# The first tile's front taken out of the turns of every batch

## The edit

In all batches the first tile's front, with the layer norm of the second tile, leaves the turns. For the first batch it stands in the setup: x and W_qkv are loaded first, GpSimd no longer clears qrows (VectorE does, in two halves, through a 32-bit view) and clears v1 after the constants, and the scaling of the projections is done at the start of turn 1. For a later batch the front stands between the steps of the old batch's last output. Helpers with the old code in them (ternary_weights, constants, key_constants, scale_projections, total, turn_ternary, projection_norms) are left out below.

```diff
 # SyncE: x tiles 0 and 1, then W_qkv, then W_tern and alpha, then the other weights
-            (W_tern, alpha -> w_small; W_qkv and 16 others -> w_all; then load(0, t))
+            for t in range(W): load(0, t)
+            sp.dma_start(wqkv[:], ...).then_inc(s["w_front"], 16)
+            (W_tern, alpha -> w_small; the 16 others -> w_all)
 # GpSimd, setup
-            g.memset(v1[:], 0.0).then_inc(s["filled"], 1)
-            for i in range(2):
-                g.memset(qrows[:, i * TILES // 2:(i + 1) * TILES // 2, :, :, :], 0.0).then_inc(s["filled"], 1)
...
-            pool.wait_ge(s["w_all"], 16 * LOADS)
-            pool.wait_ge(s["odd_even"], 1)
-            pool.wait_ge(s["ratio"], 1)
-            g.tensor_tensor(ratio[:, 1:2], ratio[:, 0:1], quarter[:, 0:1], ALU.pow).then_inc(s["root"], 1)
...
+                if b == 0:
+                    scale_x(0)
+                    scale_x(1)
+                    g.memset(v1[:], 0.0).then_inc(s["v1_zero"], 1)
+                    pool.wait_ge(s["v1_zero"], 1)
+                    g.memset(v1[:, :, :, HD:HD + 1], 1.0).then_inc(s["v1_zero"], 1)
+                    pool.wait_ge(s["odd_even"], 1)
+                    pool.wait_ge(s["w_all"], 16 * LOADS)
                 for i in range(-2, TILES):
+                    if b == 0 and i == 1:
+                        root_of_ratio()
...
+                if b + 1 < B:
+                    scale_x(TILES)
+                    scale_x(TILES + 1)
 # ScalarE, setup and the end of a batch
+                if b == 0:
+                    center_x(0); normal_x(0); center_x(1); copy_x(0); normal_x(1)
+                    relu_keys(0); exp_keys(0); copy_values(0); exp_queries(0)
+                    (then the ternary weights' copy, which was first)
...
+                if b + 1 < B:
+                    center_x(TILES)
+                    normal_x(TILES)
                 take_sums(GROUPS - 1)
+                if b + 1 < B:
+                    copy_x(TILES); center_x(TILES + 1); normal_x(TILES + 1)
+                    relu_keys(TILES); exp_keys(TILES); copy_values(TILES); exp_queries(TILES)
 # VectorE
+            def clear_rows(half):
+
+                some = slice(half * TILES // 2, (half + 1) * TILES // 2)
+                v.memset(qrows[:, some, :, :, :].rearrange("p t h s d -> p (t h s d)").bitcast(U32), 0).then_inc(s["zeroed"], 1)
...
+                if b == 0:
+                    statistics_x(0)
+                    statistics_x(1)
+                    constants()
+                    clear_rows(0)
+                    ternary_weights()
+                    phi_keys(0)
+                    phi_queries(0)
+                    clear_rows(1)
+                    key_constants()
                 for i in range(-2, TILES):
+                    if b == 0 and i == 1:
+                        scale_projections()
...
+                    if step == STEPS - KC and b + 1 < B:
+                        statistics_x(TILES)
+                        statistics_x(TILES + 1)
...
                 normalize(GROUPS - 1)
                 turned(QT - 1)
+                if b + 1 < B:
+                    phi_keys(TILES)
+                    phi_queries(TILES)
                 projected(QT - 1)
 # TensorE
+                if b == 0:
+                    turn_x(0)
+                    total()
+                    pe.wait_ge(s["w_front"], 16)
+                    project_kv(0)
+                    project_q(0)
+                    turn_ternary()
...
+                    if b == 0 and i == 0:
+                        projection_norms()
...
                 weighted(STEPS - 1, 0, QB)
+                if b + 1 < B:
+                    turn_x(TILES)
                 to_queries(GROUPS - 1)
+                if b + 1 < B:
+                    project_kv(TILES)
                 turn(QT - 1)
+                if b + 1 < B:
+                    project_q(TILES)
                 project(QT - 1)
```

More of the change, by code:

```diff
@@ L58 @@
 EPS_DEN = 1e-6
-LOADS = 17
-CONSTS = 9
+LOADS = 16
+CONSTS = 8
 SPLIT = 8388609.0
@@ L285, in two_layers @@
         mrest = sb("mrest", [P, 2, RB])
-        names = """w_small w_all filled const total_ps abs_set sum_set delta_set ndelta above tern tern_ps k_rows eps_rows
+        names = """w_front w_small w_all zeroed v1_zero filled const total_ps abs_set sum_set delta_set ndelta above tern tern_ps k_rows eps_rows
         xb st mv veps veps2 rstd xc xn xnT_ps xnT q_ps kv_ps negq negk expq expk vaug phiq phik phikT_ps phikT
@@ L336, in is_tile, with is_new @@
             return 0 <= t < TILES
+        def is_new(t, ahead):
+            return is_tile(t) and t >= ahead
         def early_entry(b, i, slot):
@@ L355, in _ @@
         def _(sp):
[L356 to L377, removed]
             def load(b, t):
@@ L419, in _ @@
                 load(0, t)
+            sp.dma_start(wqkv[:], W_qkv.rearrange("(c p) n -> p c n", p=P)).then_inc(s["w_front"], 16)
+            for dst, src in ((am[0][:, 0:C * D].rearrange("p (c n) -> p c n", c=C), W_tern.rearrange("(c p) n -> p c n", p=P)),
+                             (alpha_col[:], alpha.partition_broadcast(P))):
+                sp.dma_start(dst, src).then_inc(s["w_small"], 16)
+            loads = [(bias0_row[:], bias0.partition_broadcast(P)),
+                     (bo_row[:], bo.partition_broadcast(P)), (wout0[:], W_out.rearrange("(c p) n -> p c n", p=P)),
+                     (wout1[:], Wo.rearrange("(c p) n -> p c n", p=P))]
+            at = 0
+            for w, n in ((Wq, D), (Wk, KV * HD), (Wv, KV * HD), (gate_w, E)):
+                loads.append((w1[:, :, at:at + n], w.rearrange("(c p) n -> p c n", p=P)))
+                at += n
+            at = 0
+            for w, n in ((bq, D), (bk, KV * HD), (bv, KV * HD)):
+                loads.append((bias1_row[:, at:at + n], w.partition_broadcast(P)))
+                at += n
+            for c in range(C):
+                for w, dst in ((Wu, wu), (Wve, wve)):
+                    loads.append((dst[:, c, :].rearrange("p (e r) -> p e r", e=E),
+                                  w[:, c * P:(c + 1) * P, :].rearrange("e p r -> p e r")))
+            loads.append((woe[:], Woe.rearrange("e r n -> (e r) n").rearrange("(c p) n -> p c n", p=P)))
+            for dst, src in loads:
+                sp.dma_start(dst, src).then_inc(s["w_all"], 16)
+            assert len(loads) == LOADS
             for b in range(B):
@@ L441, in _ @@
                 g.memset(vaug[j][:], 0.0).then_inc(s["filled"], 1)
[L442 to L444 removed]
             g.iota(expert_no[:], pattern=[[1, E]], base=0, channel_multiplier=0,
                    allow_small_or_imprecise_dtypes=True).then_inc(s["filled"], 1)
[L447 removed]
+            pool.wait_ge(s["filled"], 15)
             for t in (ident, ident_h):
@@ L458, in _ @@
                 g.memset(vaug[j][:, :, HD:HD + 1], 1.0).then_inc(s["const"], 1)
-            g.memset(v1[:, :, :, HD:HD + 1], 1.0).then_inc(s["const"], 1)
-            pool.wait_ge(s["const"], 8)
+            pool.wait_ge(s["const"], 7)
             g.affine_select(out=head_rows[:], in_=head_rows[:], compare_op=ALU.is_ge, fill=0.0, base=HD - 1,
@@ L463, in _, with root_of_ratio @@
             pool.wait_ge(s["const"], CONSTS)
-            pool.wait_ge(s["w_all"], 16 * LOADS)
-            pool.wait_ge(s["odd_even"], 1)
-            pool.wait_ge(s["ratio"], 1)
-            g.tensor_tensor(ratio[:, 1:2], ratio[:, 0:1], quarter[:, 0:1], ALU.pow).then_inc(s["root"], 1)
+            def root_of_ratio():
+                pool.wait_ge(s["ratio"], 1)
+                g.tensor_tensor(ratio[:, 1:2], ratio[:, 0:1], quarter[:, 0:1], ALU.pow).then_inc(s["root"], 1)
             for b in range(B):
@@ L545, in values @@
                     j, n = t % W, upto(b, t)
+                    pool.wait_ge(s["v1_zero"], 2)
                     pool.wait_ge(s["qkv"], n)
@@ L554, in two_heads @@
                     pool.wait_ge(s["phiq"], n)
+                    if b > 0 and t == 0:
+                        pool.wait_ge(s["m_ps"], m_entry(b - 1, "turn", QT - 1, 1) + 1)
                     g.tensor_tensor(phiqx4[j], phiqT[j][:].unsqueeze(2).broadcast_to([P, C, 2, P]),
@@ L593, in _ @@
                         with_bias_o(i - 1)
-                    if is_tile(i + 2):
+                    if is_new(i + 2, 2):
                         scale_x(i + 2)
@@ L746, in query_highs @@
                     j, n = t % W, upto(b, t)
+                    act.wait_ge(s["zeroed"], 2)
                     act.wait_ge(s["qkv"], n)
@@ L779, in turn_hidden @@
                     a.activation(sT[j], bk_(j, 0).rearrange("p (c q) -> p c q", q=P), ACT.Copy).then_inc(s["sT"], 1)
+                if b == 0:
+                    center_x(0)
+                    normal_x(0)
+                    center_x(1)
+                    copy_x(0)
+                    normal_x(1)
+                    relu_keys(0)
+                    exp_keys(0)
+                    copy_values(0)
+                    exp_queries(0)
```

(155 more changed lines are left out.)

37 lines of the change are left out of this document (removed).

## The program it belongs to

```python
def _L0_attn_ref(x, W_qkv, W_out):
    q, k, v = split_heads(x @ W_qkv)                   # 16 heads of 16
    phi_q, phi_k = elu(q) + 1, elu(k) + 1
    kv_cum = cumsum(phi_k[..., :, None] * v[..., None, :], axis=2)
    numer = einsum('bhsi,bhsij->bhsj', phi_q, kv_cum)
    denom = einsum('bhsi,bhsi->bhs', phi_q, cumsum(phi_k, axis=2)) + 1e-6
    return (numer / denom[..., None]).merge_heads() @ W_out

def _L0_ffn_ref(x, weight, alpha, bias):
    delta = 0.7 * mean(abs(weight))
    return x @ (where(weight > delta, 1, where(weight < -delta, -1, 0)) * alpha).T + bias

xn = layernorm(x); x = x + _L0_attn_ref(xn) + _L0_ffn_ref(xn)
xn = layernorm(x); x = x + softmax_attention(xn) + top2_of_8_experts(xn)
```

## The kernel as it stood

| | us |
|---|---|
| median of 3 runs (lowest, highest) | 3828.94 (3819.49, 3830.83) |
| profiled execution, its own time | 3823.66 |
| its span | 3821.7 |
| PE busy | 3632.2 (95%) |
| VectorE (DVE) busy | 3171.8 (83%) |
| ScalarE (ACT) busy | 2718.7 (71%) |
| GpSimd (POOL) busy | 826.8 (22%) |

### Profiler output for the unedited kernel

The page is one execution under the profiler, slowest core; times in us unless marked ns, Lnnn a source line. Parts: engine busy times, 40 slices in busy tenths (PEclk is TensorE's granted clock), DMA queues, the critical chain, the costliest instruction groups (busy, mean ns, idle before and its releaser), DMA issues.

```text
span 3821.7 us, 80235 instructions
## 1 busy us (share of the span) xinstructions
PE 3632.2 (95%) x31722; PEld 1500.0 (39%) x31722; DVE 3171.8 (83%) x6057; ACT 2718.7 (71%) x3714; POOL 826.8 (22%) x1696
## 2 busy tenths in 40 slices
PE   5999999999899999999989999999998999999998
PEld 3566222222466522222246652222225665222222
DVE  3798999997389899999638989999953998999994
ACT  3444888889544488888944448888894445888888
POOL 5554000000355400000045540000004553000000
PEclk9999999999999999999999999999999999999999
DMA  1000000000000000000000000000000000000000
GB/s 51 15 14 13 14 12 1 12 7 1 13 14 16 23 1 12 1 12 7 1 15 14 14 24 1 12 1 12 7 1 16 14 14 19 1 12 1 12 7 7
DMA packets 43425, 42.71 MB, mean 11 GB/s; under 512 B 8112, under 2 KB 42800, under 8 KB 43056
## 3 DMA queue, kind: packets, MB, share of 16 engines
q1 hardware_dynamic: 43056, 37.57, 3.2%
HBM read 20.78 MB, written 16.78 MB: 10 GB/s over the span
## 4 chain that ended last, share of the span: by engine, by line
PE 75%; ACT 14%; DVE 5%; POOL 3%; issue 3%; ACTq 0%; POOLq 0%; DVEq 0%
PE bank L1693 22%; PE bank L1523 14%; ACT am L856 11%; PE bank L1681 10%; DVE mx L1087 4%; PE bank L1291 3%; PE bank L1443 3%; PE bank L1455 2%; PE bank L1433 2%; PE bank L1512 2%; PE bank L1343 2%; PE bank L1359 2%; PE bank L1363 2%; PE bank L1739 1%; ACT q L835 1%
## 5 line engine op out<-in xcount | busy, mean ns | idle before, releaser
L1087 DVE TENSOR_REDUCE mx<-bank 128x1 f32<-128x512 f32 (+1 forms) x4096 | 2556.7, 682 | 81.6 <-PE bank L1523 65.3
L856 ACT ACTIVATE am<-bank 128x1024 f32<-128x1024 f32 x2048 | 1980.5, 1022 | 274.1 <-PE bank L1681 247.7
L1693 PE MATMUL bank<-am,v 128*32 128x256 f32 (+1 forms) x11104 | 1170.2, 493 | 3.1 <-ACT am L856 2.3
L1681 PE MATMUL bank<-q,k 50*128 50x512 f16 x4096 | 736.8, 382 | 49.7 <-ACT am L856 14.4
L1523 PE MATMUL bank<-k,q 48*128 48x512 f16 (+1 forms) x6400 | 760.6, 305 | 23.1 <-DVE mx L1087 10.1
L1523 PEld LDWEIGHTS bank<-k,q 48*128 48x128 f16 x6400 | 244.0, 94 | 652.6 <-DVE mx L1087 539.4
L612 POOL TENSOR_TENSOR qrows<-mmax,per_unit 128x8 f16<-128x8 f32 x128 | 29.3, 229 | 2129.3 <-DVE mmax L1095 2129.3
L1681 PEld LDWEIGHTS bank<-q,k 50*128 50x128 f16 x4096 | 193.9, 93 | 596.6 <-ACT am L856 405.6
L1693 PEld LDWEIGHTS bank<-am,v 128*32 128x32 f32 x11104 | 220.3, 108 | 406.4 <-issue 398.3
L678 ACT ACTIVATE am<-bank 128x512 f32<-128x512 f32 x128 | 69.5, 595 | 213.4 <-PE bank L1343 213.4
L515 POOL TENSOR_TENSOR am<-am,causal 128x512 f32<-128x512 f32 x128 | 159.7, 1269 | 233.7 <-ACT am L678 233.7
(11 more groups left out here) (179 smaller groups left out, 3677.1 us busy)
## 6 DMA issues: line engine op xcount, KB each, us to landing
xin<-in_L_attn_x_dram SPq DMA_DIRECT2D x64, 128.0 KB, 2.2
xres_dram<-xn2T SPq DMA_DIRECT2D x64, 128.0 KB, 1.7
yt<-xres_dram SPq DMA_DIRECT2D x16, 512.0 KB, 3.8
out_dram<-yt SPq DMA_DIRECT2D x16, 512.0 KB, 2.9
wqkv<-in_L_attn_W_qkv_dram SPq DMA_DIRECT2D x1, 768.0 KB, 5.6
wu<-in_L_ffn_Wu_dram SPq DMA_DIRECT2D x2, 256.0 KB, 5.2
wve<-in_L_ffn_Wv_dram SPq DMA_DIRECT2D x2, 256.0 KB, 5.6
woe<-in_L_ffn_Wo_dram SPq DMA_DIRECT2D x1, 512.0 KB, 5.0
```

Source lines behind the costliest of these rows:

```text
L856: a.activation(probs[step % PROBS_RING][:, 2 * pair:2 * pair + 2, :], score_banks(entry), ACT.Exp, scale=HD ** -0.5).then_inc(s["s_read"], 1)
L1087: v.reduce_max(mx[pu % MAX_RING][:, side, r:r + rows, column:column + 1] if rows == 1 else mx[pu % MAX_RING][:, side, r:r + rows, column], ...
L1681: last = mm(score_banks(entry)[:, side, :], k1[rows, g, key], full[rows, :], start=True, stop=True)
L1693: last = mm(banks[HB * h:HB * (h + 1), O_BANK, some], v1[:, kc, grp % KV, :], probs[step % PROBS_RING][:, h, some], start=kc == 0 and firs ...
```

## Forecast, written ahead of the run

TensorE, busy 95% of the span, was taken to bound the kernel, though engines wait for one another where the change acts. Setup 14 plus batch ends 18 made 32 us of 3828.9: likeliest 3797 us, range 3785 to 3810.

## On the chip

Run time went down by 1.2%.

| | before | after |
|---|---|---|
| median (lowest, highest) | 3827.61 (3819.49, 3830.83), 4 runs | 3780.06 (3776.03, 3784.53), 4 runs |
| profiled execution, its own time | 3823.66 | 3784.53 |
| its span | 3821.7 | 3782.1 |
| PE, DVE busy | 3632.2, 3171.8 | 3623.7, 3179.1 |

The ratio of the times is 0.9881, 95% interval 0.9865 to 0.9896: 1.2% faster, 47.6 us by the medians. The two spans differ by 39.6 us only, since the profiled execution after is the slowest of its four and the one before is faster than its median. The busy time of PE fell by 8.5 us of these, that of DVE rose by the clearing (two times 3.47 us): the other 31.1 us are waiting of PE that went.

What follows compares the result with a forecast made beforehand.

Steps and rivals of the forecast that it cites:

- the setup: Before the first batch's turns: first chunk state 20 us earlier, less 6 us charged for the moved scaling, net 14 us.
- the batch ends: Last weighted sum to next chunk state, three times: front's matmuls fill waits, 6 us saved each, 18 in all.
- the key-value product: At a batch end: this 1.98 us product of the front pushes the old output's turn back by about 1.1 us.
- the query product: At a batch end: the queries' product pushes the old output's projection back by about 0.7 us more.
- 0.5 were allowed for: At a batch end: old output ends at about 981.3, the new keys' turn follows, chunk state starts at about 981.8.
- The first chunk state: In the setup: DVE takes it at about 22 us instead of 42, 20 us earlier.
- the steps up to it: In the setup: constants about 4.5 us, clearing until 9, weights and products until 15, phi until 17, second clearing until 21.5.
- The clearing estimate: In the setup: 4.3 us for each half of qrows on DVE, from its 0.55 us clearing of 2 x 256 uint32.
- the charge of 6 us for the scaling of the projections: Scaling, 24.11 to 31.59 us before, moves into turn 1, which hides little: 6 us charged against the setup's gain.
- VectorE's pause of some 7 us: In turn 1, where the scaling moves: DVE stands still for some 7 us.

Runs made afterwards that it cites:

- the second set of runs: The changed kernel run again with nothing further changed: 3783.00 us (4 runs), ratio 0.9895, beside 3822.51 us for the kernel before.

## Review

### Why the prediction was too careful

Forecast were 3797 us in a range of 3785 to 3810, a gain of 32 us: 14 in the setup, 18 at the batch ends. Measured were 3780.06 us, a gain of 47.6 us by the medians of four runs each; all eight runs of the changed kernel average 3781.6 us, all 38 of the kernel before 3825.1, a gain of 43.5 us. The other 4.1 us are the luck of the first runs. The direction was right, and so was the reason: at both places PE waited on a chain through the other engines, and it waits less now. The sizes of two terms were too small, and a third was put at nothing. "At equal clock" below means times brought to the same mean granted clock of TensorE, at 2.9 us for each 0.001, which is how the 27 runs of the kernel before that were timed beside the experiments differ among themselves.

- **Main cause, and the step that failed first: the batch ends.** With their part of the change alone the kernel took 3798.57 us instead of 3825.80: 27.2 of the gain, where 18 were forecast. The order alone gives 7.4 us at each of the three ends: from the last weighted sum to the next batch's chunk state (its first tile's product of keys and values) 8.47 us pass instead of 15.83, with the new tile's matmuls in the waits between the old output's steps, and PE is busy for 8.12 of these 8.47 us. The prediction had 6 us: the key-value product was to push the turn back by 1.1 us and the query product the projection by 0.7 more. Measured against the last weighted sum, the turn starts 0.7 us later and the projection 1.0 us later in all, not 1.8, as DVE's copies end late enough to hide most of the query product. The chunk state then starts 0.15 us behind the end of the projection, where 0.5 were allowed for. The old output is delayed by 0.9 us, which the 7.4 us already bear. In the sum it is 22 instead of 18 us; at equal clock the ends alone gained 22.5.
- **The setup.** The first chunk state was forecast 20 us earlier and came 20.1 us earlier (21.90 instead of 42.01), and the steps up to it came as forecast. The clearing estimate held too: 4.3 us for a half, 3.47 us of record and 0.80 us ahead of it. The Trainium skill, VectorE: DVE Perf Modes, "Zero memsets can be issued as uint32 (trn2)", has a memset take one cycle per element and advises the 32-bit view. The trace agrees in that the time goes by the word, 4.3 us for 4096 and 0.55 for two times 256; no run here makes a long clearing by 16-bit elements on VectorE. What was mis-sized is the charge of 6 us for the scaling of the projections, which moved from the setup into turn 1. In plain time more was lost behind the first chunk state, 7.8 us: by the third tile 12.3 us were left. But 4 of these are the clock (see below). The kernel with the setup part alone gained 12.2 us, and 16.8 us at equal clock, so that the charge at equal clock is 20.1 - 16.8 = 3.3 us. Nor did the scaling fall into VectorE's pause of some 7 us: it stands ahead of the first tile's residual, whose input from PE came 18.9 us earlier (36.45 instead of 55.38) and it itself only 13.8 (42.70 instead of 56.45), and a pause of 7.95 us still follows it.
- **What the setup's gain rests on.** With the clearing moved to DVE and nothing else, the scaling of the projections, the setup's last step, started 4.3 us earlier, not the 13.79 that the clearing took before: DVE then waited 5.02 us for the last weights, and the gain was 3.9 us at equal clock. The first tile's front, run ahead of that landing, is what makes room for the rest. Where the scaling stands matters little: put back into the setup, it delayed the first tile's residual by 3.2 us and the time by 2.0 us, 0.7 at equal clock, which four runs each don't tell from nothing.
- **The clock, which the prediction left out.** At equal mean granted clock the parts gave 16.8 and 22.5 us, the whole 39.1 and 37.7 us in its two sets of runs: they add up. What is left of the 43.5 us, about 5 us, goes with a mean clock of 0.9938 where the kernel before has 0.9921: 0.0017 at 2.9 us for 0.001. In the second set of runs, beside runs of the kernel before from the same time, the clocks differ by only 0.0009 and the mean times by 40.5 us, so this part is the least certain. The ends' part alone had 0.9935, the setup's part alone 0.9902. The profiles show where. Both profiles of the changed kernel have 10.2 us at half clock in the first turns of batches 2 to 4, where the kernel before has 20.5, though the one of the ends' part alone has 17.1. In the setup and the first turns of batch 1 the first of them has 20.5 where the kernel before has 10.2; at 0.4 us each that is 4 us lost, and with them the 12.3 us by which the third tile is earlier come to 16.4, near the 16.8.
- **What stays open** is why the two parts together have a higher clock than the kernel before, although these two shifts about cancel. In the profiles the changed kernel has less at half clock in the rest of the program too, 23.9 and 18.2 us where the kernel before has 27.7 and its two parts alone 27.9 and 34.6; no run shows the cause. Nor is it shown what in the new order spares the first turns. It is not that PE's waits in the old output are gone: with matmuls in those waits PE was busy for 14.05 of 15 us, the clock fell in the next turns as before, and the mean clock was 0.9925. In that kernel 7 us with PE busy for only 4.22 still followed. The Trainium skill, TensorE: Matmul & The Clock Gate, "What's actually happening", has the lower clock as the default state, and activity releases it. The traces agree in part only: some falls come behind such sparse work, but the one at 357 us in the kernel before came behind 17 us in which PE was busy for 15.46.

### What to carry to other kernels

Where one stage's last output and the next stage's first input are each a chain over several engines, put the steps of the one between those of the other in every engine's order: each chain's matmuls fill the waits of the other, and here the old output was delayed by only 0.9 us. To price that, align both chains at their common start and let each engine's copies hide what PE inserts, instead of adding the inserted matmuls up. Where run times spread by a quarter of a per cent, record each run's granted clock and compare kernels at equal clock: it makes parts add up which otherwise don't (12.2 and 27.2 us in plain time, 43.5 for the whole).

### What the runs showed of the hardware

- One us at half clock cost 0.4 us in this kernel, by a 6.8 us stretch that one trace has and the other has not (2.7 us). In the times it is 2.9 us for 0.001 of mean clock, and this explains most of the spread of the kernel before, 3820.4 us (clock 0.994) to 3831.6 us (0.990).
- The clock fell to its lower level in the second turn of a batch although PE had been busy for 14.05 of the 15 us ahead of the turns; between lay 7 us with PE busy for 4.22. It also fell in the last turns of a batch, behind 17 us with PE busy for 15.46.
- A float32 matmul of 128x512 shows as two records that start 0.43 us apart; a dozen records of six such matmuls took 5.31 us.
- A clearing of 4096 32-bit words for each partition on VectorE has a record of 3.47 us, but with 0.80 us ahead of it in which the engine waited for nothing seen, 4.3 us in all.
